# Experts' second layer: every second chunk as three f32r products of parts

**Profile.** The page is one execution under the profiler, slowest core; times in us unless marked ns, Lnnn a source line. Parts: engine busy times, 40 slices in busy tenths (PEclk is TensorE's granted clock), DMA queues, the critical chain, the costliest instruction groups (busy, mean ns, idle before and its releaser), DMA issues.

```text
span 1484.6 us, 17096 instructions
## 1 busy us (share of the span) xinstructions
PE 1423.0 (96%) x6192; PEld 699.3 (47%) x6192; DVE 1022.3 (69%) x1928; ACT 1036.0 (70%) x831; POOL 702.8 (47%) x555
## 2 busy tenths in 40 slices
PE   6999999999999999999999999699999999999974
PEld 3433433434433433433443443256666666666643
DVE  6786777777777777777787776744567576575564
ACT  2799789789879978978978979644555454554531
POOL 4568767777777777678768768600000000000000
PEclk9999999999999999999999999799999999999985
DMA  3001111010011001002001003332101011010100
GB/s 112 0 16 23 29 30 23 15 44 23 16 37 30 16 19 48 16 16 51 16 16 38 22 16 102 80 137 87 46 20 64 1 65 58 8 65 15 50 8 8
DMA packets 45845, 55.08 MB, mean 37 GB/s; under 512 B 13824, under 2 KB 32512, under 8 KB 44608
## 3 DMA queue, kind: packets, MB, share of 16 engines
q1 hardware_dynamic: 45760, 53.97, 12.2%
HBM read 49.11 MB, written 4.85 MB: 36 GB/s over the span
## 4 chain that ended last, share of the span: by engine, by line
PE 89%; DVE 7%; POOL 1%; ACT 1%; issue 1%; DMA 1%; SPq 0%; DVEq 0%; POOLq 0%
PE sc L383 15%; PE y L1076 14%; PE av L396 14%; PE pj L74 12%; PE z L74 12%; PE sc L378 5%; PE pj L362 4%; PE pj L412 4%; PE pj L404 2%; DVE w L541 2%; PE tb L1012 1%; POOL wsum L303 1%; PE tb L1026 1%; PE tb L1039 1%; DMA bout<-in_b_out 1%
## 5 line engine op out<-in xcount | busy, mean ns | idle before, releaser
L541 DVE TENSOR_SCALAR w<-sc 128x1024 f32<-128x1024 f32 x256 | 301.5, 1219 | 117.1 <-PE sc L383 116.0
L914 ACT ACTIVATE hr<-z,b 128x512 f32<-128x512 f32 x256 | 175.8, 687 | 239.4 <-PE z L74 239.2
L303 POOL TENSOR_TENSOR wsum<-wsum,w 128x512 f32<-128x512 f32 x256 | 329.3, 1286 | 20.1
L632 ACT ACTIVATE w<-w 128x2048 f32<-128x2048 f32 x128 | 237.7, 1906 | 144.4 <-DVE w L541 144.0
L1076 PE MATMUL y<-hr,w 128*128 128x512 f32 x512 | 261.4, 593 | 0.0
L383 PE MATMUL sc<-query,key 64*128 64x512 f32 x1024 | 254.4, 615 | 0.0
L396 PE MATMUL av<-w,vt 128*64 128x512 f32 x1024 | 237.7, 607 | 6.2 <-DVE gT L548 5.4
L636 ACT ACTIVATE w<-w 128x2048 f32<-128x2048 f32 x128 | 240.5, 1903 | 0.4
L640 ACT ACTIVATE w<-w 128x2048 f32<-128x2048 f32 x128 | 239.9, 1899 | 0.0
L74 PE MATMUL z<-xs_h,w_h 128*128 128x512 f32 x256 | 201.3, 786 | 0.1
L289 POOL TENSOR_TENSOR sqq<-query 128x512 f32<-128x512 f32 x64 | 66.7, 1041 | 224.0 <-DVE query L495 221.9
(11 more groups left out here) (173 smaller groups left out, 1909.7 us busy)
## 6 DMA issues: line engine op xcount, KB each, us to landing
hT<-head_recips SPq DMA_DIRECT2D x64, 256.0 KB, 4.0
rb<-routing SPq DMA_DIRECT2D x8, 2048.0 KB, 7.3
w<-in_W SPq DMA_DIRECT2D x16, 256.0 KB, 4.9
xa<-in_X SPq DMA_DIRECT2D x8, 256.0 KB, 4.4
xc<-in_X SPq DMA_DIRECT2D x8, 256.0 KB, 2.8
x<-xc SPq DMA_DIRECT2D x8, 256.0 KB, 4.0
out<-prod SPq DMA_DIRECT2D x8, 256.0 KB, 2.3
x<-x SPq DMA_DIRECT2D x1, 1792.0 KB, 11.5
```

The costliest lines, as they stand in the source:

```text
L303: nc.gpsimd.tensor_tensor(wsum[:, u, :], wsum[:, u, :], w[:, j % 2, u, c, :], ALU.add).then_inc(s_added, 1)
L541: nc.vector.tensor_scalar(w[:, s, 2 * r:2 * r + 2, c, :], sc[:, i, :, :], 0.0, None, ALU.max).then_inc(s_d2, 1)
L632: nc.scalar.activation(w[:, j % 2, u, :, :], w[:, j % 2, u, :, :], ACT.Sqrt).then_inc(s_sqrt, 1)
L914: nc.scalar.activation(hr[:, n % HR, :], z[:, n % 2, :], ACT.Relu, bias=b1[:, n % NU:n % NU + 1]).then_inc(S["hr"], 1)
```

**Old kernel.**

| | profiled execution | 60 to 500 us | 1100 to 1200 us | 1200 to 1300 us | 1300 to 1400 us |
|---|---|---|---|---|---|
| time, us | 1486.39 (span 1484.6) | 440 | 100 | 100 | 100 |
| TensorE busy, us | 1423.0 | 438.24 | 100.00 | 100.00 | 100.00 |
| VectorE busy, us | 1022.3 | 328.54 | 62.45 | 61.44 | 65.06 |
| ScalarE busy, us | 1036.0 | 376.31 | 51.04 | 51.95 | 53.29 |
| GpSimd busy, us | 702.8 | 332.63 | 0.00 | 0.00 | 0.00 |
| granted TensorE clock | 0.979 | 1.00 | 1.00 | 1.00 | 1.00 |

**Task.**

```python
# input_emb = layernorm(x); E = 8 experts, D = 128, H = 512; all experts are computed
routed = top-2 softmax weights, 0 for the other experts
h = jax.nn.relu(jnp.einsum('bsd,edh->ebsh', input_emb, W1) + b1[:, None, None, :])
expert_out = jnp.einsum('ebsh,ehd->ebsd', h, W2) + b2[:, None, None, :]
return jnp.einsum('bse,ebsd->bsd', routed, expert_out)
```

**Modification.** From the second batch on, every odd chunk's second layer is made of three f32r products of parts: high x high, low x high, high x low. ScalarE writes the relu of such a chunk twice, first in f32r (the high part), then in f32. GpSimd subtracts the first from the second, which gives the low part. VectorE splits the odd chunks of W2 into parts in chunks 24 to 31 of the first batch. The other chunks stay as they are.

```diff
...
         above = sb("above", [P, 2, NC])
         keep = sb("keep", [P, 2, NC])
 
+        w2s = [sb("w2_h", [P, NE * NF // 2, D], F32R), sb("w2_l", [P, NE * NF // 2, D], F32R)]
+        hrs = [sb("hr_h", [P, HR // 2, T], F32R), sb("hr_l", [P, HR // 2, T], F32R)]
+
         gel, res = o1, prod
 
         z = psum("z", [P, 2, T])
...
+        def in_parts(n):
+            return n >= NU and n % 2 == 1
 
         nat = "p (c d) -> p c d"
 
...
             att_gpsimd(pool)
             pool.wait_ge(att["x1_out"], 16 * B)
             nc.gpsimd.memset(kv[:, :, 2 * D:2 * D + 1], 1.0).then_inc(S["ones2"], 1)
+            for n in range(NU + 1, B * NU, 2):
+                m = n // 2
+                pool.wait_ge(S["hr"], n + 1)
+                nc.gpsimd.tensor_tensor(hrs[1][:, m % (HR // 2), :], hr[:, n % HR, :],
+                                        hrs[0][:, m % (HR // 2), :].bitcast(F32), ALU.subtract).then_inc(S["lo"], 1)
 
         @block.scalar
         def _(act):
...
 
             def hidden(n):
                 act.wait_ge(S["z"], n + 1)
+                if in_parts(n):
+                    nc.scalar.activation(hrs[0][:, n // 2 % (HR // 2), :], z[:, n % 2, :], ACT.Relu,
+                                         bias=b1[:, n % NU:n % NU + 1])
                 nc.scalar.activation(hr[:, n % HR, :], z[:, n % 2, :], ACT.Relu, bias=b1[:, n % NU:n % NU + 1]).then_inc(S["hr"], 1)
 
             def step(b, k):
...
                 if n == NF:
                     pe.wait_ge(S["rwT"], 1)
                 pe.wait_ge(S["hr"], n + 1)
-                m = nc.tensor.matmul(y[:, g % 2, :], w2[:, k, :], hr[:, n % HR, :], start=(i == 0), stop=(i == NF - 1))
+                if in_parts(n):
+                    pe.wait_ge(S["lo"], (n - NU) // 2 + 1)
+                    m = product(nc, y[:, g % 2, :], [w[:, k // 2, :] for w in w2s],
+                                [v[:, n // 2 % (HR // 2), :] for v in hrs], start=False, stop=(i == NF - 1))
+                else:
+                    m = nc.tensor.matmul(y[:, g % 2, :], w2[:, k, :], hr[:, n % HR, :], start=(i == 0), stop=(i == NF - 1))
                 if i == NF - 1:
                     m.then_inc(S["y"], 1)
 
...
             for b in range(B + 2):
                 if b == 1:
                     pe.wait_ge(S["in_tail"], 16 * len(tail_loads))
+                    pe.wait_ge(S["w2s"], NE * NF)
                 for k in range(NU):
                     step(b, k)
 
...
                 V.tensor_copy(w1s[0][:, e, :], w1[:, e, :]).then_inc(S["w1s"], 1)
                 dve.wait_ge(S["w1s"], 2 * e + 1)
                 V.tensor_tensor(w1s[1][:, e, :], w1[:, e, :], w1s[0][:, e, :].bitcast(F32), ALU.subtract).then_inc(S["w1s"], 1)
+
+            def split_w2(e):
+                chunks = slice(NF // 2 * e, NF // 2 * (e + 1))
+                source = w2[:, NF * e + 1:NF * (e + 1):2, :]
+                V.tensor_copy(w2s[0][:, chunks, :], source).then_inc(S["w2s"], NF // 2)
+                dve.wait_ge(S["w2s"], NF * e + NF // 2)
+                V.tensor_tensor(w2s[1][:, chunks, :], source, w2s[0][:, chunks, :].bitcast(F32),
+                                ALU.subtract).then_inc(S["w2s"], NF // 2)
 
             def weigh(g):
                 b, e = g // NE, g % NE
...
                     output(NQ - 1)
                 if (b, k) == (0, 21):
                     add_output(B - 1)
+                if b == 0 and k >= 24:
+                    if k == 24:
+                        dve.wait_ge(att["x1_out"], 16 * B)
+                    dve.wait_ge(in_w2[k - 24], 16)
+                    split_w2(k - 24)
 
             att_step, weighted_values, sums, reciprocals, output, add_output = att_vector(dve)
             att_step(NQ - 1, 0)
```

More of the change, by code:

```diff
@@ L775, in build_rest @@
         fa = psum("fa", [P, T])
-        names = """in_x in_b2 in_rest_x in_last_x in_front in_tail ones2 w1s chain_f chain_t
+        names = """w2s lo in_x in_b2 in_rest_x in_last_x in_front in_tail ones2 w1s chain_f chain_t
                  stats_f mv_f std_f rstd_f xn_f turn_f xT_f logits exp rw rwT_ps rwT rwd rb xs z hr y ye ya yT_ps
```

**Estimate beforehand.** TensorE was taken to bound the stretch that the change touches. 112 chunks at 0.16 us give back about 17.9 us, to 1467.2 us; about 4 us taken back gives 1471 us, with a range of 1466 to 1479 us.

**After the run.** Run time went down by 1.1%.

The changed kernel takes 1469.11 us (median of 4 runs, 1468.7 to 1471.37) against 1485.41 us (4 runs of before). The ratio is 0.9888, with a 95% interval of 0.9877 to 0.99; the kernel is 16.3 us faster, between 14.9 and 18.3. The profiled execution took 1468.7 us, its span is 1466.6 us.

What follows compares the result with a forecast made beforehand.

Steps and rivals of the forecast that it cites:

- The main cause: TensorE's second-layer chunks: three f32r products take 0.70 us instead of 0.86, so 112 converted chunks give back about 17.9 us.
- That the added work lies off the path: Second relu fits ScalarE's idle time (load 52% to 75%); GpSimd's 112 subtractions and VectorE's 5 us split fit too.
- The 4 us taken back: Second normalization's square root: GpSimd slows VectorE, the doubled relu misses its time by 0.5 us in seven batches; perhaps the split.
- The way to a slower kernel: At 21 table loads, VectorE slowed by GpSimd holds ScalarE, extra relu falls on TensorE: about 35 us, 1502 us; slower 0.06.

**Why the prediction was right, and which of its sizes were off.**

It was predicted that the kernel goes from about 1485 to 1471 us, between 1466 and 1479 us; 1469.1 us was measured.

**The main cause.** TensorE sets the pace while the experts run, and it needs less time for three f32r products than for one plain f32 product. With the products changed and the added relu and subtraction left out, a batch with 16 converted chunks took 57.18 us instead of 59.94 us: 0.17 us per chunk, and 18.7 us from the first hidden sums of the second batch to the last of all (414.5 to 395.8 us), a stretch with 109 of the 112 converted chunks. The prediction read 0.86 and 0.70 us from the chain of waits and took 0.16 us for each of 112, 17.9 us in all. The step held, and its size was 0.8 us small: 0.01 us too little per chunk, and three chunks too many. Those three come behind the last hidden sums, where VectorE sets the time. The two f32r groups of an odd chunk lie back to back, and six such products, started 0.23 us apart, take 1.38 us, while an even chunk takes 1.55 us. The Trainium skill ("FP8 and Floating Point Precision", section TensorE Precision Notes) says that a true FP32 product is four passes through the array; 0.86 us against 0.23 us for one f32r product, 3.7 times as much, agrees with it roughly.

**That the added work lies off the path.** Right at the old pace: with the second relu, the subtraction and the split all there, but the plain product kept, the stretch took 414.54 us where it had taken 414.52 us. In the changed kernel ScalarE's load was expected at 75% and came to 69%. The prediction's own terms give 71% (0.35 us more per chunk of 1.86 us, on 52%), and a relu that follows another without a wait starts 0.58 us behind it, not 0.69. GpSimd's subtractions were put at one in three microseconds and came one in 3.6.

**The 4 us taken back.** This sum was the weak step, in size and in place. It was 0.5 us in each of seven batches, at the square root of the second normalization, where GpSimd would delay the statistics. There is a loss in the step that follows that root, but of 0.09 us, and the same again behind the other square root of a batch, 1.1 us in all (395.8 to 396.9 us for the stretch). It comes from the doubled relu behind a table load of 1.28 us, not from GpSimd: the load followed the relu in front of it within 0.02 us, and the last statistics were there 0.02 us after it began, long before it ended. The doubled relu ends just as TensorE wants the bank of hidden sums.

**What was not in the sum.** 1.1 us were lost behind the last chunk. There VectorE sets the time; GpSimd's last subtraction began 0.29 us before VectorE's multiplication by the router's weights, which then took 1.64 us instead of 0.69. The prediction named this effect (0.69 to 1.65 us beside GpSimd) and looked for it in the batches, where VectorE has idle time to pay with: over 300 us it was still waiting for TensorE for 34 us in front of one operation alone. With GpSimd kept away from that one multiplication, its time was 0.69 us again and 1.0 us came back. The Trainium skill ("SBUF — State Buffer", section Who interferes with whom) says that a VectorE instruction with two SBUF inputs contends with a GpSimd instruction that reads SBUF, that the ports they share are an exclusive lock, and that the order of issue decides who blocks; the 1.64 us agree, being 0.69 us counted from about the end of the subtraction.

**The sum.** 18.7 - 1.1 - 1.1 = 16.5 us, against 16.3 us measured (14.9 to 18.3). The forecast had 17.9 - 4 = 14: a gain taken too small and a cost taken too large, which both pulled it to the slow side. So the time did not fall into the range because errors cancelled.

**The way to a slower kernel.** It was three table loads per batch, at which VectorE, slowed by GpSimd, holds ScalarE and the extra relu falls on TensorE at full length, 35 us in all. The trace has four table loads per batch. At the pace of the change those for the two square roots cost 0.09 us each per batch, and the other two nothing. Both of its mechanisms exist, but apart from each other. With one product less per odd chunk the kernel waited 0.55 and 0.57 us per batch for the relu behind the two square roots, and 0.33 us at a third place that is no table load: there TensorE waited for VectorE's result of the linear attention, in front of which a multiplication of two SBUF tensors took 0.86 us beside GpSimd instead of 0.22. Of the 26 us that this kernel should have gained, 16 to 17 came through.

The rest of the time behind the last chunk: it was 0.15 us above before with the last expert plain. The traces place this, within their rounding, in front of VectorE's multiplication, which began 2.11 us after the last hidden sums before, and 2.28 to 2.29 us after them in this kernel, the changed one, and the one with no subtraction; it is the 0.17 us by which the last converted chunk of the stretch brings those sums forward, while VectorE keeps its time. With no subtraction at all another 0.18 us came after the multiplication (52.49 us to the end, 52.31 before), among TensorE's products between VectorE's steps, where the granted clock was 0.59 in both, between the two levels of 1.2 and 2.4 GHz; why this execution was the slower one there stays open.

**What to carry to other kernels.**

When one engine runs without a gap, price a change by that engine's step, and measure the step over a whole period (here a batch), not over single pieces of a chain: hundredths of a microsecond times a hundred chunks are the error of the sum. Then check the engines around it at the places where their slack is least, such as a rare long operation (here a table load) or a result that TensorE fetches soon after it is made (here o of the linear attention), and not at their mean load; a shorter step uses up the slack that the longer one left. Last, look at the stretch where another engine takes over the critical path: extra work on GpSimd that is free under a busy TensorE costs time where VectorE sets the pace (here 0.95 us for one meeting).

**What the runs showed of the hardware.**

- VectorE does not slow down evenly beside GpSimd. In the trace after the change, with GpSimd busy about 37% of the time, its product of two SBUF tensors of 128x512 took 1.66 us on average in front of the router's score, and the sums of the weighed outputs, also two SBUF tensors, 0.74 us against 0.69 us. It is decided by which of the two began first. The router's product, while there were subtractions, began 0.16 to 0.29 us into one and took 1.64 to 1.66 us; a sum that began 0.92 us into one took 0.90 us. Where VectorE began first, it kept its time and the subtraction took 1.72 us instead of 1.27:

```profile
1107.97 0.69 DVE L1337 TENSOR_TENSOR yT<-yT,ye 128x512 f32<-128x512 f32 x1
```

```profile
1108.07 1.72 POOL L882 TENSOR_TENSOR hr_l<-hr,hr_h 128x512 fp32r<-128x512 f32 x1 [2.05 <-ACT hr L928]
```

Operations with one operand in PSUM kept their 0.75 us. But the cast of one SBUF tensor of 128x512 to f32r, which begins 0.5 us into a subtraction in every batch, took 1.51 us instead of 0.42, so the loss is not bound to two SBUF operands.
- A table load cost 1.28 us and nothing behind it: it began 0.02 us after a relu ended, and the square root started 0.02 us after it (1181.93 + 0.69; 1182.63 + 1.28; 1183.93). The Trainium skill ("ScalarE: Activation LUTs", section What ACT_TABLE_LOAD costs) gives about 1283 ns for the load, which agrees, and about 1380 ns of drain beside it, which this trace does not have at that place; the measurement decides here.
